# A two-layer graph kernel: layer loops written out, and the opening in another order

## The diff under test

Every `Fori` of the two layers is replaced by a Python loop that writes all bodies out, on all five engines; one short loop of GpSimd that clears the accumulator between the layers stays. VectorE still reads the bases of the tiles at run time. The opening is reordered: x is loaded in nine parts and normalised part by part with its statistics, ScalarE normalises every fourth tile, the table comes first, and the scans of the counts follow it, beside the first gathers. The counts themselves are stored, and the reciprocal is taken later, on `coef`, in pieces between the bodies of the first layer.

```diff
--- before.py
+++ after.py
@@ -233,20 +233,15 @@
             body(0)
             at = 1
             for stop in [*sorted(between), PRE]:
-                if stop > at:
-                    with eng.Fori(at, stop) as i:
-                        body(i)
+                for i in range(at, stop):
+                    body(i)
                 at = stop
                 if stop in between:
                     between[stop]()
             beside = beside or body
-            beside(PRE)
-            with eng.Fori(PRE + 1, PRE + NBATCH - 1) as i:
+            for i in range(PRE, PRE + NBATCH):
                 beside(i)
-            beside(PRE + NBATCH - 1)
-            with eng.Fori(PRE + NBATCH, LAST_BODIES) as i:
-                body(i)
-            for i in range(LAST_BODIES, NPOOL + 1):
+            for i in range(PRE + NBATCH, NPOOL + 1):
                 body(i)
...
-            sp.dma_start(cnt_arrays[0], dst_halo).then_inc(S["counts_in_loaded"], 16)
-            sp.dma_start(xq[:, 0:parts[1], :], tiled(x, 0, parts[1])).then_inc(s_x[0], 16)
-            sp.dma_start(brow[:, :, :].rearrange("p k f -> p (k f)"), rows.partition_broadcast(P)).then_inc(S["weights_loaded"], 16)
-            for n in range(1, 4):
-                sp.dma_start(xq[:, parts[n]:parts[n + 1], :], tiled(x, parts[n], parts[n + 1])).then_inc(s_x[n], 16)
-            sp.wait_ge(S["pad_zeroed"], 1)
-            sp.dma_start(xq[0:NREST, NTF, :], x[NTF * P:N, :]).then_inc(s_x[3], 16)
+            def load_x(n):
+                t0, t1 = PARTS0[n][0] * G, min((PARTS0[n][-1] + 1) * G, NTF)
+                sp.dma_start(xq[:, t0:t1, :], tiled(x, t0, t1)).then_inc(s_x[n], 16)
+
+            load_x(0)
+            sp.dma_start(brow[:, :, :].rearrange("p k f -> p (k f)"), rows.partition_broadcast(P)).then_inc(S["rows_loaded"], 16)
+            load_x(1)
             sp.dma_start(wmat[:, :, :], mats.rearrange("k p f -> p k f")).then_inc(S["weights_loaded"], 16)
             sp.dma_start(we_sb[:, :], we).then_inc(S["weights_loaded"], 16)
+            for n in range(2, len(PARTS0)):
+                load_x(n)
+            sp.wait_ge(S["pad_zeroed"], 1)
+            sp.dma_start(xq[0:NREST, NTF, :], x[NTF * P:N, :]).then_inc(s_x[-1], 16)
+            sp.dma_start(cnt_arrays[0], dst_halo).then_inc(S["counts_in_loaded"], 16)
             sp.dma_start(dloc[:, :].bitcast(I32), dst_tiles).then_inc(S["tile_arrays_loaded"], 16)
...
-                sp.wait_ge(S["scalars_ready"], 1 + 2 * PARTS * n)
+                sp.wait_ge(S["scalars_ready"], 2 * PARTS) if n else sp.wait_ge(S["counts_made"], 1)
...
-                with sp.Fori(at, stop) as i:
+                for i in range(at, stop):
                     loads0(i)
                 at = stop
                 what()
-            with sp.Fori(PRE + 1, PRE + NBATCH - 1) as i:
-                edges0(i, i - PRE)
-            loads0(PRE + NBATCH - 1)
-            with sp.Fori(PRE + NBATCH, NBODY) as i:
-                edges0(i)
-            edges0(NBODY)
+            for i in range(PRE + 1, NBODY + 1):
+                loads0(i)
...
-            each(pool, NBODY, lambda i: gather(0, p_table, i))
-            gather(0, p_table, NBODY)
+            for i in range(NBODY + 1):
+                gather(0, p_table, i)
...
-            each(pool, NBODY, lambda i: gather(1, h_table, i))
-            gather(1, h_table, NBODY)
+            for i in range(NBODY + 1):
+                gather(1, h_table, i)
...
-            act.wait_ge(S["var0_ready"], 1)
-            act.activation(sc_a[:, :], var[:, :], ACT.Sqrt, bias=eps[:, :]).then_inc(S["root0_ready"], 1)
-
-            def table_p(c, h, i):
-                if has(c):
-                    act.wait_ge(S["normed0_turned"], c + 1)
-                    if later(c, 2):
-                        act.wait_ge(S["p_in_psum"], c - 1)
-                        act.wait_ge(S2["ht_stored"][h], 16 * i)
-                    act.activation(ht0[h], ps_z[h][:, :], ACT.Relu).then_inc(S["ht0_ready"], 1)
-                if has(c, 1):
-                    c, h, i = before(c, h, i)
-                    act.wait_ge(S["p_in_psum"], c + 1)
-                    if later(c, 2):
-                        act.wait_ge(S2["p_stored"][h], 16 * i)
+
+            def root0(n):
+                act.wait_ge(S["var0_ready"], n + 1)
+                act.activation(columns(sc_a, PARTS0[n]), columns(var, PARTS0[n]), ACT.Sqrt, bias=eps[:, :], scale=1.0 / P).then_inc(S["root0_ready"], 1)
+
+            def table_p(c):
+                h = c % 2
+                if c < NBATCH:
+                    at = c * G + G - 1
+                    act.wait_ge(S["scale0_ready"], c // 3 + 1)
+                    if c >= 2:
+                        act.wait_ge(S["normed0_turned"], c - 1)
+                    act.activation(normed0[h][:, G - 1, :], xq[:, at, :], ACT.Identity, bias=mean[:, at:at + 1], scale=sc_a[:, at:at + 1]).then_inc(S["fourth0_ready"], 1)
+                if 0 <= c - 1 < NBATCH:
+                    c1, h1 = c - 1, 1 - h
+                    act.wait_ge(S["normed0_turned"], c1 + 1)
+                    if c1 >= 2:
+                        act.wait_ge(S["p_in_psum"], c1 - 1)
+                        act.wait_ge(S2["ht_stored"][h1], 16 * (c1 // 2))
+                    act.activation(ht0[h1], ps_z[h1][:, :], ACT.Relu).then_inc(S["ht0_ready"], 1)
+                if 0 <= c - 2 < NBATCH:
+                    c2 = c - 2
+                    act.wait_ge(S["p_in_psum"], c2 + 1)
+                    if c2 >= 2:
+                        act.wait_ge(S2["p_stored"][h], 16 * (c2 // 2))
                     act.activation(p_out[h], ps_m1t[h][:, :], ACT.Copy).then_inc(S["p_ready"], 1)
 
-            pairs(act, table_p, lag=1)
+            root0(0)
+            for n, part in enumerate(PARTS0):
+                if n + 1 < len(PARTS0):
+                    root0(n + 1)
+                for c in part:
+                    table_p(c)
+            table_p(NBATCH)
+            table_p(NBATCH + 1)
...
+            def clear(a, z):
+                act.activation(acc[:, a:z], zeroc[:, :].to_broadcast([P, z - a]), ACT.Copy).then_inc(S["sums_zeroed0"], 1)
+
+            act.wait_ge(S["limits0_made"], 1)
+            clear(0, LEN + 2)
             act.wait_ge(S["counts_made"], 1)
-            at0, at1 = 2 * LEN + 2, 3 * LEN + 2
-            for a, b_ in ((0, at0), (at1, NP)):
-                act.activation(acc[:, a:b_], zeroc[:, :].to_broadcast([P, b_ - a]), ACT.Copy).then_inc(S["sums_zeroed0"], 1)
+            clear(LEN + 2, 2 * LEN + 2)
+            clear(3 * LEN + 2, NP)
             act.wait_ge(S["dloc_ready"], 1)
             act.wait_ge(S["scalars_stored"], 16)
-            act.activation(acc[:, at0:at1], zeroc[:, :].to_broadcast([P, at1 - at0]), ACT.Copy).then_inc(S["sums_zeroed0"], 1)
+            clear(2 * LEN + 2, 3 * LEN + 2)
             fill(0)
...
-            link(dve.memset(keep[:, :], 0.0))
-            dve.wait_ge(S["counts_in_loaded"], 16)
-            equalities(cnt_arrays, 1)
-            cnt_eq = cnt_arrays[4]
-            link(dve.tensor_reduce(keep[:, 0:1], cnt_eq[:, 0:LEN], AX.X, ALU.min))
-            link(dve.tensor_reduce(keep[:, 1:2], cnt_eq[:, 1:LEN + 1], AX.X, ALU.min))
-            forward(cnt_arrays, cnt_eq[:, 0:LEN], onec[:, :].to_broadcast([P, LEN]), ALU.mult, ALU.add, 0.0, 1)
-            back_over(cnt_arrays, 1)
-            dve.sem_inc(S["counts_made"], 1)
-
-
-            for n in range(4):
-                dve.wait_ge(s_x[n], 16 if n < 3 else 32)
-                with dve.Fori(parts[n] // (3 * G), parts[n + 1] // (3 * G)) as c:
-                    for third in range(3):
-                        row_stats(q_tile, 3 * c + third)
-            row_stats(q_tile, NBATCH - 1)
-            link(dve.memset(keep[:, 2:3], 0.0))
-            mean_and_var()
-            dve.sem_inc(S["var0_ready"], 1)
-
-
-            dve.wait_ge(S["weights_loaded"], 48)
+            def raw_stats(n, chunk):
+
+                me, se, mo, so = (stat6[:, chunk[0] * G:(chunk[-1] + 1) * G, j] for j in (1, 2, 4, 5))
+                mu, v = columns(mean, chunk), columns(var, chunk)
+                link(dve.tensor_tensor(mu, me, mo, ALU.subtract))
+                link(dve.scalar_tensor_tensor(v, mu, P / 4.0, mu, ALU.mult, ALU.mult))
+                link(dve.tensor_tensor(v, v, se, ALU.add))
+                return mu, v, me, mo, so
+
+            def shift_and_scale(chunk):
+                r, mu = columns(sc_a, chunk), columns(mean, chunk)
+                link(dve.reciprocal(r, r))
+                return dve.scalar_tensor_tensor(mu, mu, -0.5, r, ALU.mult, ALU.mult)
+
+            dve.wait_ge(S["rows_loaded"], 16)
             link(dve.tensor_tensor(b["b_self"], b["b_self"], b["b_nb"], ALU.add))
             biases, bias_parts = flat(brow[:, 0:4, :]), flat(bias3[:, :, :])
             link(dve.tensor_copy(split, biases))
@@ -769,16 +779,45 @@
                 if part == 1:
```

(107 more changed lines are left out.)

## What the kernel has to compute

```python
h = relu(layernorm(x))
m = relu(concat(h[src], edge_attr_64) @ W_msg.T + b)      # 412,500 edges
m = relu(m @ W_msg2.T + b2)
x = x + concat(h, segment_sum(m, dst) / max(cnt, 1)) @ W_apply.T + b_apply
h = relu(layernorm(x))
alpha = softmax of edge_weight over the edges of each dst
agg = normalize(segment_sum(alpha * h[src], dst))
comb = normalize(0.5 * (h @ W_self + b_self + agg @ W_nb + b_nb))
x = x + layernorm(comb) * gamma + beta
```

## The kernel as it stood

| | us |
|---|---|
| median of 3 runs (lowest, highest) | 11080.0 (11070.59, 11112.26) |
| the profiled execution, its own time | 11096.56 |
| its span in the trace | 11094.3 |
| PE busy | 5466.0 (49%) |
| PE weight loads busy | 4240.2 (38%) |
| DVE busy | 3712.2 (33%) |
| ACT busy | 1123.0 (10%) |
| POOL busy | 6148.5 (55%) |

### Its profile

The page is one execution under the profiler, slowest core; times in us unless marked ns, Lnnn a source line. Parts: engine busy times, 40 slices in busy tenths (PEclk is TensorE's granted clock), DMA queues, the critical chain, the costliest instruction groups (busy, mean ns, idle before and its releaser), DMA issues. The chain is left out here.

```text
span 11094.3 us, 113937 instructions
## 1 busy us (share of the span) xinstructions
PE 5466.0 (49%) x26549; PEld 4240.2 (38%) x26549; DVE 3712.2 (33%) x14115; ACT 1123.0 (10%) x2074; POOL 6148.5 (55%) x6486
## 2 busy tenths in 40 slices
PE   4566666656656566565666533333333333333335
PEld 3444444444444444444444433222222222222224
DVE  5233223222222222222222433333333333333336
ACT  2111111111111111111111200000000000000002
POOL 2555545555544444545455466666666666666664
PEclk8777777777777777777777655655555555555556
DMA  4222222222222222222212222221111111111112
GB/s 142 53 52 53 54 52 53 55 52 53 61 61 61 59 62 62 59 52 54 52 52 53 66 56 55 53 54 50 46 45 45 46 45 45 45 45 46 46 45 73
DMA packets 402851, 613.77 MB, mean 55 GB/s; under 512 B 171715, under 2 KB 261679, under 8 KB 401871
## 3 DMA queue, kind: packets, MB, share of 16 engines
q0 software_dynamic: 206336, 422.99, 14.7%
q1 hardware_dynamic: 183232, 183.30, 6.1%
q10 hardware_dynamic: 13200, 6.56, 0.2%
HBM read 576.45 MB, written 35.92 MB: 55 GB/s over the span
## 5 line engine op out<-in xcount | busy, mean ns | idle before, releaser
L497 POOL DMA_INDIRECT rows_ring<-p_table,idx x3224 | 3073.5, 953 | 3125.9 <-DMA idx<-in_src_ring 1657.7
L845 DVE TENSOR_TENSOR acc<-acc,bank 128x128 f32 x6448 | 1823.5, 283 | 6553.0 <-remote 3238.4
L497 POOL DMA_INDIRECT rows_ring<-h_table,idx x3224 | 3058.9, 949 | 1698.5 <-issue 927.2
L848 DVE TENSOR_SCALAR onehot<-iota,dloc,coef 128x128 f32<-128x128 f32 x4840 | 1697.2, 353 | 432.7 <-issue 374.2
L1018 PE MATMUL bank<-onehot,work 128*128 128x128 f32 x6448 | 1106.7, 327 | 1089.9 <-ACT work L570 579.6
L1018 PE MATMUL bank<-onehot,rows_ring 128*128 128x128 f32 x3232 | 772.2, 414 | 1737.5 <-DVE onehot L848 914.9
L1018 PEld LDWEIGHTS bank<-onehot,work 128*128 128x128 f32 x6448 | 1011.2, 239 | 1132.3 <-issue 736.7
L1018 PE MATMUL bank<-work,rows_ring 128*128 128x128 f32 x3216 | 752.4, 408 | 1362.7 <-DVE work L848 694.9
L1018 PEld LDWEIGHTS bank<-onehot,rows_ring 128*128 128x128 f32 x3232 | 666.3, 305 | 1840.5 <-issue 1028.4
L1018 PEld LDWEIGHTS bank<-work,rows_ring 128*128 128x128 f32 x3216 | 650.7, 300 | 1463.8 <-issue 818.4
L1018 PEld LDWEIGHTS bank<-wmat,work 128*128 128x128 f32 x6848 | 1125.1, 233 | 63.4 <-issue 24.1
(11 more groups left out here) (129 smaller groups left out, 1062.7 us busy)
## 6 DMA issues: line engine op xcount, KB each, us to landing
work<-in_edge_t SPq DMA_DIRECT2D x403, 256.0 KB
rows_ring<-p_table,idx POOLq DMA_INDIRECT x3224
rows_ring<-h_table,idx POOLq DMA_INDIRECT x3224
idx<-in_src_ring SPq DMA_DIRECT2D x404, 8.0 KB
ht_rows<-rows_ring SPq DMA_DIRECT2D x25, 256.0 KB, 2.4
p_table<-rows_ring SPq DMA_DIRECT2D x25, 256.0 KB, 2.5
work<-ht_rows SPq DMA_DIRECT2D x25, 256.0 KB
h_table<-work ACTq DMA_DIRECT2D x25, 256.0 KB
```

What stands on the lines that cost most here:

```text
L497: pool.indirect_dma_start(out=rows_ring[:, 16 * h + G * k + j, :], out_offset=None, in_=table[:, :], in_offset=bass.IndirectOffsetOnAxis(a ...
L845: dve.tensor_tensor(win, win, ps_sum[layer][k % slots][:, j * P:(j + 1) * P], ALU.add).then_inc(added, 1)
L848: ins = dve.tensor_scalar(hot_slots[layer][k % slots][:, j * P:(j + 1) * P], iota[:, :], dloc[:, ds(t, 1)], coef[:, ds(t, 1)], ALU.is_equa ...
```

## Expected

The prediction took the kernel to be bound by how steadily GpSimd can issue gathers, with no engine full. From 11080 us it took 2100 for stalls and 45 for the opening, giving 8935, taken as 8930 us, range 8350 to 10100.

## On the chip

New time over old: 0.9784, so faster.

| | us |
|---|---|
| before, median of 4 runs (lowest, highest) | 11083.58 (11070.59, 11112.26) |
| after, median of 4 runs (lowest, highest) | 10855.49 (10826.09, 10872.07) |
| ratio, 95% interval | 0.9784 (0.9768 to 0.9799) |
| span of the profiled execution after | 10870.3 |

The change is 2.2% faster where 19% was forecast. Three parts of the page of the kernel after follow: the busy time of the engines, the DMA queues (packets, MB, share of 16 engines), and the rows that answer to the earlier trace rows.

A forecast was written before the change was run, and what follows sets the result against it.

The forecast's parts named there:

- The floor of the gathers: In each layer, a gather takes 0.94 us and 0.30 us of issue, so 3224 back to back take about 4030 us.
- The size of the stalls: In both layers, time above back-to-back gathers, when ring slots or indices come late: 2026 + 727 = 2750 us.
- The cause of the stalls: In the layers' loops, instructions supplied anew after each jump back; written-out code recovers three quarters of the stalls, about 2100 us.
- Register arithmetic: In the looped bodies, waits need register arithmetic; written out they become constants, also on SyncE and GpSimd; no separate size given.
- The opening: Before the first layer, the first gather no longer waits for scans or all statistics, the reciprocal leaves the path: about 45 us.
- The case for the other side: In both layers, never-reused straight code is fetched beside the gathers; stalls grow a tenth, about 11300 us; slower chance 0.06.

## Afterwards

### Why the prediction was wrong

**The main cause.** What holds this kernel back is the density of GpSimd's own gathers, and writing the loops out does not change that. While gathers follow each other every 1.25 us for ten microseconds and more, TensorE, and in the looped kernel VectorE too, from time to time runs at a fraction of its pace, until GpSimd finds no free ring slot, or no new indices, and has to pause. Shown in two ways. With three of four gathers left out and the loops kept, the kernel took 5245 us instead of 10944, with every matmul still done. And with all gathers kept, a pause of 1.1 us after each group of four made the changed kernel take 0.908 of the time before (0.906 to 0.911), where the change alone takes 0.978. The granted clock does not explain it: in the second layer TensorE's gaps of over 8 us went from 182 to 0 though the clock fell from 0.58 to 0.51 of full speed.

**The floor of the gathers: right.** The prediction put a gather at 0.94 us and 0.30 us of issue, 4030 us a layer back to back. After the change the single gather is the same, 958 and 947 ns on average, and in the timeline the gathers start 1.25 us apart.

**The size of the stalls: right.** It put 2750 us on what the two layers lose above that floor. The change left nearly all of it: from first to last gather the first layer went from 6055 to 5949 us and the second from 4738 to 4668 us, 106 and 70 us, 176 us in both.

**The cause of the stalls: wrong, and this is the step that failed.** The prediction read VectorE's one instruction per one to two microseconds inside the loops as instructions that were supplied late after each jump back, and credited straight code with three quarters of the stalls, 2100 us. Straight code brought 1.15% when it stood alone (ratio 0.9885, 0.9858 to 0.9911), about 125 us. Two rows had spoken against the reading before the run. The page before lists 83 packets and 0.94 MB in the instruction queues for 113,937 instructions, which leaves no room for a supply at each pass: the written-out kernel, which runs straight on, carried 5.99 MB for 94,616. And TensorE showed the same trickle, 2.43 us before one matmul, in code that had already been written out; the prediction quoted that row and only took a quarter off for it. One counter-example in the trace is not a discount on a mechanism; it says that the jump back is not what does it.

**Register arithmetic: right in kind, small in worth.** In a loop VectorE computes addresses and semaphore values with register instructions; written out, its register, load and wait instructions fell from 20,281 to 9,784. In a slow spell each took about 0.70 us instead of about 0.05, so VectorE had 2317 that took over 0.6 us before and 12 after. It is not only that there are fewer: of the 6448 register instructions that the written-out code keeps, none took over 0.06 us. So for VectorE the prediction had half of the cause. Its slow spells need the loops and the dense gathers together: with the loops kept and a quarter of the gathers only 3 such instructions were slow. That cure did not free the layers, because TensorE took over as the engine that is late. The waits of the second layer show the hand-over. They are taken from 7500 to 10500 us (us in total, times, longest), first of the kernel before, then of the kernel after:

```profile
DVE acc L845 <- issue: 1238.4, 844, 8.2
PEld bank L1018 <- issue: 1208.5, 261, 16.0
```

```profile
PEld bank L1056 <- issue: 2174.6, 496, 17.9
DVE acc L884 <- remote: 1750.4, 311, 18.4
```

VectorE no longer stumbles over its own instructions, it waits for TensorE, whose waits on nothing visible grew from 1208.5 to 2174.6 us. With three of four gathers left out, where no spell comes, the loops took 5245 us and the written-out code 5000 us (one run each). Less 31 us for the opening that is about 200 us, and it is what the loops cost as such.

**The opening: right.** The prediction took 45 us off. The first gather moved from 145.67 to 91.42 us and VectorE's first sum from 196.22 to 160.19 us; the opening alone, with the loops put back, was worth 0.28% (0.9972, 0.9957 to 0.9986), about 31 us, and its interval of 16 to 48 us holds the 45. The rows of the kernel after:

```profile
91.42 1.97 POOL L493 DMA_INDIRECT rows_ring<-p_table,idx  x1 [89.30 <-issue]
...
160.19 0.29 DVE L884 TENSOR_TENSOR acc<-acc,bank 128x128 f32 x1 [10.11 <-PE bank L1056]
```

**The case for the other side did not come.** The prediction feared that straight code, fetched once and never reused, would make the stalls grow by a tenth. It fetched 5.99 MB instead of 0.94 MB beside the gathers, and no kernel got slower by it; with the pause of 1.1 us a group, 6.22 MB were fetched and the long gaps of TensorE went from 273 to 8.

**What stays open.** The two parts alone multiply to 0.9972 x 0.9885 = 0.986, and both together measured 0.978; they were timed on different chips, whose times of the kernel before differ by 1%, and the missing 0.7% was not traced. And what in the chip the dense gathers occupy is not shown. Halving the bytes of each gather changed nothing (10847 us against 10855 us), so it is their number, or that of their packets, in time; whether it is the writing of descriptors by GpSimd, their reading by the DMA engines or the semaphore updates was not tried. Nor is it shown what is slowed: it may still be the supply of instructions, in loops and straight code alike. In one spell of the changed kernel three matmuls in a row started at 4049.89, 4051.99 and 4054.79 us, 2.10 and 2.80 us apart, three and four times the 0.70 us of VectorE's slow instructions. The pause was tried on written-out code alone. The Trainium skill, "DMA: Bandwidth & Descriptors", section "SWDGE vs HWDGE vs iDMA", says that GpSimd's descriptors are written by software into rings that lie in SBUF; no run here shows whether these rings are the place of the conflict.

### What to carry to other kernels

When an engine stalls with nothing to wait for, look at what another engine does at the same moment before blaming its own code: here 308 of TensorE's 314 long gaps in the layers before, and 265 of 270 after, began inside a run of GpSimd's gathers (gathers starting at most 1.7 us apart), and such runs fill only about three quarters of the time. Test such a suspicion by taking the suspected load away (a quarter of the gathers) and by spacing it (a pause); both are edits of a few lines. A pause can be worth more than the whole rewrite of the loops: here it took another 7% off the changed kernel (0.908 against 0.978), and the rewrite had brought 1%. Put it only where the stalls cost more than the pause. From first to last gather the first layer went from 5949 to 4956 us, but the second from 4668 to 4906 us; a pause in the first layer alone would come to about 9820 us (an estimate, 10060 less 238, not run). And set the bytes in the instruction queues against the number of instructions before crediting unrolling with a supply of code: 8 bytes an instruction says that the loops' code is kept.

### What was not expected of the hardware

- With gathers of 128 rows back to back every 1.25 us, TensorE falls into spells, and so does VectorE where its code is looped, its register instructions taking about 0.70 us instead of 0.05. Before the change TensorE had 317 gaps of over 8 us from one weight load to the next, 3788 us of 11094. At 6.1 us per four gathers instead of 5.0 there were 8 such gaps, 132 us.
- The spells need time to build up. In the kernel before, half of the long gaps of TensorE began 9 to 14 us after the first gather of a run. Of VectorE's register, load and wait instructions 110 of 7246 were slow in the first 5 us of a run, and 956 of 1808 between 10 and 20 us. They do not need GpSimd's pause to end: after the change 67 of 270 gaps ended in one.
- The gathers themselves don't suffer: in the kernels before and after, half of them had landed within 2.2 us of their start, and 9 of 10 within 2.3 us, by the records of their packets.
- With the pause of 1.1 us after each group the granted clock of the first layer rose from 0.74 to 0.82 of full speed, a mean over its two levels, while TensorE's busy share went from 62% to 78%. In the second layer, where TensorE is busy about a third of the time, it fell from 0.58 to 0.51, close to the lower level of 1.2 GHz.
